# Local attention's score loop: another software pipelining of five steps over three engines

### Which function is being tuned?

```python
scores = jnp.einsum('bhqd,bhkd->bhqk', q, k) / jnp.sqrt(jnp.float32(D))
invalid = (col > row) | (row - col >= W)            # W = 32
scores = jnp.where(invalid, neg_inf, scores)
masked_attn = jnp.where(invalid, 0.0, jax.nn.softmax(scores, axis=-1))
gene_means = jnp.mean(jax.nn.sigmoid(masked_attn), axis=-1)
denom = gene_means + 0.5
sum_inv = jnp.sum(1.0 / denom, axis=2, keepdims=True)
fitness = 1.0 / (denom * sum_inv)
scores = scores + jnp.log(fitness)[..., None]
attn = jax.nn.softmax(scores, axis=-1)
out = jnp.einsum('bhqk,bhkd->bhqd', attn, v).transpose(0, 2, 1, 3).reshape(b, t, E)
```

### What does the change do?

ScalarE's turn m now does the score copy and the values of tile m+1, the exp of tile m, the tanh of tile m-2 and the output of tile m-3. TensorE's turn does the weighting of tile m-3 first, and then scores and values of tile m+1. GpSimd makes the probabilities ahead of the two cuts. VectorE's loop is as it was. The values have six buffers instead of four, all cleared once ahead of the loop.

```diff
+            N_VALUES = 6
-            values = [take((85 + 2 * i) * K, GW).rearrange("p (j c) -> p j c", j=4) for i in range(4)]
+            values = [take((85 + 2 * i) * K, GW).rearrange("p (j c) -> p j c", j=4) for i in range(N_VALUES)]
...
-            pool.memset(take(85 * K, 4 * GW), 0.0)
+            pool.memset(take(85 * K, N_VALUES * GW), 0.0)
...
-                for m in range(NT + 2):
-                    if m < NT:
-                        scores(m)
-                        new_values(m)
-                    if m >= 2:
-                        weighted_values(m - 2)
+                for m in range(-1, NT + 3):
+                    if 0 <= m - 3:
+                        weighted_values(m - 3)
+                    if m + 1 < NT:
+                        scores(m + 1)
+                        new_values(m + 1)
...
                     pool.wait_ge(s_turned, m + 1)
-                    own_pool(pool.tensor_tensor(former_t[m % 2], own_t[m % 2], on_all_x(former), ALU.mult))
-                    pool.tensor_tensor(own_t[m % 2], own_t[m % 2], on_all_x(own), ALU.mult).then_inc(s_cut, 1)
                     if m >= 2:
                         pool.wait_ge(s_summed, m - 1)
                     pool.tensor_tensor(prob[m % 2], score[m % 4], bcast(rl[:, m, :], W), ALU.mult).then_inc(s_prob, 1)
+                    own_pool(pool.tensor_tensor(former_t[m % 2], own_t[m % 2], on_all_x(former), ALU.mult))
+                    pool.tensor_tensor(own_t[m % 2], own_t[m % 2], on_all_x(own), ALU.mult).then_inc(s_cut, 1)
...
+                def values_kept(m):
...
+                    act.wait_ge(s_values, m + 1)
+                    if m >= N_VALUES:
+                        act.wait_ge(s_weighed, m - N_VALUES + 2)
...
+                for m in range(-1, NT + 3):
+                    if m + 1 < NT:
+                        former_half(m + 1)
+                        values_kept(m + 1)
+                    if 0 <= m < NT:
                         act.wait_ge(s_below, m + 1)
                         act.activation(score[m % 4], score[m % 4], ACT.Exp, scale=SC).then_inc(s_exp, 1)
-                    if 1 <= m <= NT:
-                        act.wait_ge(s_prob, m)
-                        act.activation(prob[(m - 1) % 2], prob[(m - 1) % 2], ACT.Tanh, scale=0.5).then_inc(s_tanh, 1)
-                    if m >= 2:
-                        act.wait_ge(s_weighed, m - 1)
-                        act.activation(ACC[:, m - 2, :], psum[:, 4 + m % 2, 0:D], ACT.Copy).then_inc(s_out, 1)
+                    if 0 <= m - 2 < NT:
+                        act.wait_ge(s_prob, m - 1)
+                        act.activation(prob[m % 2], prob[m % 2], ACT.Tanh, scale=0.5).then_inc(s_tanh, 1)
+                    if 0 <= m - 3:
+                        act.wait_ge(s_weighed, m - 2)
+                        act.activation(ACC[:, m - 3, :], psum[:, 4 + (m - 3) % 2, 0:D], ACT.Copy).then_inc(s_out, 1)
```

More of the change, by code:

```diff
@@ L905, in windowed_attention @@
             former_t, own_t = [wide(77 + 2 * i) for i in range(2)], [wide(81 + 2 * i) for i in range(2)]
-            values = [take((85 + 2 * i) * K, GW).rearrange("p (j c) -> p j c", j=4) for i in range(4)]
[L907 to L911, removed]
+            values = [take((85 + 2 * i) * K, GW).rearrange("p (j c) -> p j c", j=4) for i in range(N_VALUES)]
+            same_k, bias_v = take(97 * K, P), take(97 * K + P, D)[0:1, :]
+            bias_col = take(98 * K + 3 * W, 1)
+            turned_mask, former, own = (take(98 * K + W * k, W) for k in range(3))
+            fourfold = [take((99 + 2 * i) * K, GW).rearrange("p (j k w) -> p j k w", j=4, k=4) for i in range(2)]
             per_row = lambda k: take((104 + k) * K, NT * NH).rearrange("p (i x) -> p i x", i=NT)
@@ L963, in weighted_values @@
                                                    (former_t if former_one else own_t)[m % 2][:, 8 * r + 4 * A + j, :],
-                                                   heads_of(values[t // 4 % 4][:, t % 4, :], r, A), start=former_one, stop=not former_one,
+                                                   heads_of(values[t // 4 % N_VALUES][:, t % 4, :], r, A), start=former_one, stop=not former_one,
                                                    skip_group_check=True)
@@ new lines, in former_half @@
+                def former_half(m):
+                    if m >= 2:
+                        act.wait_ge(s_values, m - 1)
+                    rows = YT[:, m * P:(m + 1) * P].rearrange("p (j w) -> p j w", j=4)
+                    act.activation(fourfold[m % 2], rows.unsqueeze(2).broadcast_to([P, 4, 4, W]), ACT.Copy).then_inc(s_fourfold, 1)
+                    act.wait_ge(s_scored, m + 1)
+                    if m >= 4:
+                        act.wait_ge(s_prob, m - 3)
+                    act.activation(score[m % 4], both_halves(m)[:, :, 0:W], ACT.Copy).then_inc(s_first, 1)
@@ new lines, in values_kept @@
+                def values_kept(m):
+                    of_k = lambda t, k: t.rearrange("p j (A k x) -> p j A k x", A=2, k=4)[PARTS[k], :, :, k, :]
+                    act.wait_ge(s_values, m + 1)
+                    if m >= N_VALUES:
+                        act.wait_ge(s_weighed, m - N_VALUES + 2)
+                    for k in range(4):
+                        kept = act.activation(of_k(values[m % N_VALUES], k), of_k(psum[:, 6 + m % 2, :].rearrange("p (j c) -> p j c", j=4), k),
+                                              ACT.Copy)
+                    kept.then_inc(s_kept, 1)
```

### What does the profiler show before the change?

How to read it: one execution, slowest core, us unless ns; L and a number is a source line. 1 busy time by engine, 2 the same in 40 slices (tenths; PEclk the granted TensorE clock), 3 DMA queues, 4 the chain that set the end, 5 groups by cost and what they waited for, 6 DMA issues and landing times. The chain is left out here.

```text
span 1819.7 us, 36342 instructions
## 1 busy us (share of the span) xinstructions
PE 1245.1 (68%) x13313; PEld 630.3 (35%) x13313; DVE 1187.6 (65%) x3279; ACT 947.3 (52%) x1500; POOL 563.0 (31%) x1032
## 2 busy tenths in 40 slices
PE   2754433343766778898998663676678789988846
PEld 2743333243653212222223353445222222222336
DVE  4358344562576889998776245247788999887335
ACT  0227533321234558888787523024357688888622
POOL 2321233404675332023112333156433100111423
PEclk9977556656856889999998778676689999999869
DMA  9410000002100110000000036000000000000012
GB/s 240 96 41 1 2 1 2 2 12 64 56 1 1 68 33 2 1 1 2 3 2 2 18 104 172 1 2 1 1 1 2 2 1 2 1 2 1 13 40 81
DMA packets 59137, 49.01 MB, mean 27 GB/s; under 512 B 7105, under 2 KB 54194, under 8 KB 58610
## 3 DMA queue, kind: packets, MB, share of 16 engines
q1 hardware_dynamic: 53282, 35.84, 7.6%
q0 software_dynamic: 4736, 9.74, 1.6%
q10 hardware_dynamic: 944, 1.10, 0.2%
HBM read 32.72 MB, written 18.38 MB: 28 GB/s over the span
## 5 line engine op out<-in xcount | busy, mean ns | idle before, releaser
L1701 ACT ACTIVATE arena<-psum 128x1024 f32<-128x1024 f32 (+3 forms) x640 | 560.6, 897 | 186.4 <-PE psum L1594 174.9
L1753 DVE TENSOR_REDUCE arena<-psum 128x1 f32<-128x512 f32 x768 | 480.2, 684 | 66.7 <-PE psum L1584 62.9
L1610 PE MATMUL psum<-arena 128*9 128x256 f32 (+2 forms) x4352 | 346.4, 395 | 2.7 <-ACT arena L1701 1.8
L1584 PE MATMUL psum<-arena 64*128 64x512 bf16 (+3 forms) x1280 | 240.9, 372 | 121.6 <-DVE arena L1753 57.6
L1758 DVE CUSTOM_DVE_ANT_0 arena<-psum,wqkv 128x384 bf16<-128x384 f32 (+3 forms) x512 | 230.4, 487 | 78.1 <-PE psum L1584 76.9
L1594 PE MATMUL psum<-arena 64*128 64x512 bf16 (+3 forms) x1280 | 234.1, 363 | 19.4 <-ACT arena L1701 14.7
L1818 POOL TENSOR_SCALAR_AFFINE_SELECT arena<-arena 128x256 f32<-128x256 f32 x256 | 103.2, 407 | 319.6 <-ACT arena L1701 316.9
L1584 PEld LDWEIGHTS psum<-arena 64*128 64x128 bf16 x1280 | 64.0, 94 | 377.8 <-DVE arena L1753 199.8
L1610 PEld LDWEIGHTS psum<-arena 128*9 128x9 f32 x4352 | 67.5, 89 | 175.6 <-issue 132.5
L1796 POOL CAST arena<-arena 128x16 bf16<-128x16 f32 x64 | 16.3, 255 | 327.5 <-DVE arena L1764 325.3
L677 DVE TENSOR_SCALAR small<-psum,YT 128x128 f32<-128x128 f32 x168 | 50.6, 343 | 77.6 <-PE psum L587 76.9
(11 more groups left out here) (353 smaller groups left out, 2023.1 us busy)
## 6 DMA issues: line engine op xcount, KB each, us to landing
arena<-taps SPq DMA_DIRECT2D x8, 1024.0 KB, 11.2
big_w<-in_w SPq DMA_DIRECT2D x2, 2048.0 KB, 21.6
ACCn<-made_rows SPq DMA_DIRECT2D x16, 256.0 KB, 4.1
regions<-sorted_rows SPq DMA_DIRECT2D x5, 741.8 KB, 4.5
sorted_rows<-arena SPq DMA_DIRECT2D x2, 1483.5 KB, 15.0
ACCn<-regions SPq DMA_DIRECT2D x32, 64.5 KB, 1.8
w<-in_w SPq DMA_DIRECT2D x2, 1024.0 KB
ACCn<-sorted_rows SPq DMA_DIRECT2D x6, 258.0 KB, 3.8
```

What stands on the lines that cost most here:

```text
L1584: pe.matmul(psum[:, b, 0:w], plain_q[v % 2][rows, a, i * P:(i + 1) * P], keys[rows, 2 * hq + a, c * GW:c * GW + w], start=True, stop=True) ...
L1610: mm = pe.matmul(psum[32 * hh:32 * hh + 9, O_BANK, lo:hi], values[:, tile_of(v, j), 4 * hq + hh, :], prob[(t + hh // 2) % N_PROB][:, hh % ...
L1701: act.activation(prob[t % N_PROB][:, :, off:GW], both, ACT.Exp, scale=INV_SQRT_HD).then_inc(a_got, 1)
L1753: dve.tensor_reduce(place, bank[:, 0:w], AX.X, ALU.max).then_inc(a_max_got, 1)
```

### How fast was the old version?

| | us |
|---|---|
| median of 3 runs | 1834.03 |
| the profiled execution: its own time | 1820.98 |
| its span | 1819.7 |
| first and last mask copy of the loop (L984) start at | 200.5 and 346.4 |
| last tanh sum of the loop (L1004) ends at | 359.5 |
| memset of the values, 2048 columns (L918), ahead of the loop | 1.80 |
| ScalarE, one each: rows fourfold L1033, score copy L1037, exp L1047, tanh L1050, output L1053 | 0.62, 0.59, 0.63, 0.63, 0.28 |

### What was expected?

ScalarE's own order was to bound the loop at 5.3 us a tile: from 1834 us, 66 us saved over 15 intervals, less about 1.5 for the drain and 0.9 for the memset, gives 1767 us, 8 times in 10 between 1754 and 1783.

### Did it help?

Faster: a run takes 4.0% less time than it did.

The changed kernel took 1758.01 us (median of 4 runs, 1754.45 to 1759.08), and the kernel before, on the same chips, 1830.45 us. The ratio is 0.9601, 95% interval 0.9565 to 0.9637: 72 us less. The profiled execution of after has a span of 1755.9 us, and its own time was 1757.22.

The account below looks back on a forecast made before the run.

Parts of the forecast that it names:

- a ring of waits: Score loop: each tile goes round ScalarE, GpSimd and VectorE almost without overlap, 9.7 us on average; the change cuts this.
- The 15 intervals: Score loop, between the 16 mask copies: shrinking from 9.73 to 5.3 us each was to give 66 us.
- ScalarE's order: Score loop after the change: ScalarE's own sequence sets the pace, 5.45 us a tile at about half clock, taken as 5.3.
- neither is stretched: Score loop: GpSimd and VectorE run together without slowing, as near the loop's end before: cut 1.27 us, transpose 0.71.
- the lowest possible: Score loop: VectorE's 4.2 us with gaps stops the gain near 4.7 us a tile, even if the projection shrinks.
- The end of the stage: Drain behind the loop: loses about 1.5 us, because the last product goes ahead of the two cuts.
- The memset: Ahead of the loop: the longer clearing adds 0.9 us; its 2048 columns took 1.80 before.
- The other way: Score loop: reversed order makes a new ring, about 10.3 us a tile, 1845 us; slower by over 0.5% had chance 0.01.

### Why was the prediction right, and where a step of it missed?

The prediction was 1767 us (1754 to 1783), a gain of 67 from 1834.03; measured were 1758.01 us and a gain of 72 from 1830.45. The lower start, the median with one more run, is 3.6 of the 9 us between 1767 and 1758.

**The cause.** The forecast was that a ring of waits held the loop and that the change opens it. This is right. Before the change, one tile at a time went around a ring of waits: ScalarE's score copy, VectorE's mask and transpose, GpSimd's two cuts and product, ScalarE's tanh, and only then the next score copy. This took 9.73 us a tile on average (10.08 in the steady turns, where the prediction read 10.2) with no engine busy for more than 4.2 us of it. The change puts other tiles' work between those steps, and a tile costs 5.13 us. The 15 intervals of the loop account for 68.9 of the 72 us. This was forecast, and it is shown twice: with the later tanh and outputs alone put into the kernel before, the interval falls to 5.41 us and the kernel to 1766.47 us; with the tanh alone put back in the changed kernel, to one tile behind as it was before, it stays at 5.10 us and 1757.97 us. Neither distance of the tanh by itself is needed: the later tanh opens the ring without the running ahead, and the changed kernel stays open without the later tanh. What the running ahead brings without GpSimd's new order and the later outputs was not run.

**The new pace: right size, wrong engine.** The forecast took ScalarE's order as the bound: 5.45 us at a granted clock of about half (its terms add up to 5.43), 5.3 with some allowance. ScalarE's turn at that clock was sized well: in the trace of after it is 5.33 us where the projection of the values takes 2.05 us (exp at 239.39 and 244.72), and 4.42 where it takes 1.13 (exp at 244.72 and 249.14). But ScalarE isn't what ends last. VectorE is: it is busy 29.09 us of 30, waits for no other engine from 222 us to the last mask copy, and its mask copies follow each other at 5.12 to 5.13 us in most turns at either length of the projection. Where VectorE was relieved and ScalarE did bound, the mean was 4.87 us (without GpSimd's cuts), not 5.3. That the measured 5.13 lies near the forecast 5.3 is luck: ScalarE's pace was forecast too slow and VectorE's too fast, and the two errors met.

**The step that failed: "neither is stretched".** The forecast looked at one overlap near the end of the loop before, a cut of GpSimd (1.27 us) beside a transpose of VectorE (0.71 us), and took it for every pair. A transpose reads one tensor. The subtraction of the maximum reads two from the on-chip memory, as GpSimd's cuts do, and it and a cut exclude each other: it takes 1.52 us instead of 0.69, and the second cut 1.60 instead of 1.26. This lifted VectorE's floor from 4.3 to 5.12 us, where the forecast had 4.7 as the lowest possible (with the cuts ahead of the product, a turn of 4.29 us was measured). With the cuts left out, the subtraction took 0.69 us again. With the cuts ahead of the product, it started 0.05 us before a cut and took 0.69, and the cut took 1.77. The price in the whole kernel is small, because ScalarE stands close behind: without the cuts the interval is 4.87 us and the kernel 1755.37 us, not clearly apart from 1758.01. The trace of the kernel before held stretched pairs too: VectorE's instruction of 3.19 us beside GpSimd's long addition, and one of 1.76 us over 32 columns beside the memset.

The Trainium skill, "SBUF — State Buffer", section "Who interferes with whom", has this as a rule: a VectorE instruction with two inputs in SBUF contends with a GpSimd instruction that reads SBUF, one with at most one input outside its two-port modes doesn't, and issue order decides who blocks. This case's traces agree in all points that they touch: 0.69 us and 1.52 us for the same subtraction by who started first, and beside GpSimd's work an unstretched 0.71 us transpose and 0.69 us reduction.

**The end of the stage: too small.** The forecast gave 1.5 us for the product that now goes ahead of the cuts. The end of the stage became 3.7 us shorter: 1.8 us before the last tanh sum starts, which is where the forecast term lies, and 1.9 us that the forecast didn't have. The 1.9 are the same exclusion in another place: VectorE's first fitness instruction waited for GpSimd's 4.5 us addition of the bias and took 3.19 us; now the addition starts behind it, it waits for the last cut alone and takes 1.29 us. With the cuts put back ahead of the product, the end of the stage grew from 12.64 to 17.30 us, which ate the 4.3 us that the loop had gained: 1760.20 us.

**The memset** was forecast to cost 0.9 us and cost 0.86.

**The other way.** A new ring, with 1845 us, didn't form: no turn of the loop took longer than 6.24 us. By its own terms (15 intervals 0.57 us longer, one extra turn of 10.3, the memset) that case comes nearer 1854 than 1845; nothing hung on it.

### What carries over to other kernels?

When no engine is over half busy in a loop, look for the ring: for each engine, what ended its idle time, until the names repeat. One tile of distance at one place of the ring can be enough, and the others then bring little: here the tanh and outputs moved alone brought 63 us, and everything together 72. Once the ring is open, engines overlap that hardly did, so list which of their instructions read two tensors from the on-chip memory before taking their lone durations as the new floor (an instruction with one input was held up here too, the `tensor_scalar`); and look at which of the two starts first, since that one is not delayed.

### What did the runs show of the hardware?

An instruction that is kept waiting by the other engine is not shown as idle time; its own duration grows. VectorE's subtraction, started while GpSimd's cut ran, ended 0.54 us after the cut's end in the changed kernel. With the tanh and outputs later alone it met a later part of the cuts and took 1.06 us:

```profile
246.71 1.26 POOL L1020 TENSOR_TENSOR arena<-arena 128x512 f32<-128x512 f32 x1
...
247.46 1.06 DVE L991 TENSOR_TENSOR arena<-arena 128x512 f32<-128x512 f32 x1
247.93 1.50 POOL L1023 TENSOR_TENSOR arena<-arena 128x512 f32<-128x512 f32 x1
```

There the cut ends at 247.97 and the subtraction 0.55 us later, at 248.52. GpSimd's product, issued meanwhile, takes 1.50 us instead of 1.05. The length of the subtraction is thus a question of where it starts.

Two inputs alone don't make an instruction wait; they mattered where both were in SBUF, the on-chip memory that GpSimd reads. In after, VectorE did this one, with one input in PSUM, during GpSimd's long addition (292.23 to 296.79), and it took 0.42 us, as long as one of the same shape with GpSimd idle (L1083, at 299.15):

```profile
295.34 0.42 DVE L1077 TENSOR_TENSOR arena<-arena,psum 128x256 f32<-128x256 f32 x1 [0.68 <-PE psum L1107]
```

Small instructions suffer too. Beside GpSimd's memset of after, VectorE took 2.47 us over 32 columns, and the record ends just behind the memset (200.75 against 200.72):

```profile
198.06 2.66 POOL L919 MEMSET arena<- 128x3072 f32 x1 [16.67 <-ACTq L175]
198.28 2.47 DVE L926 TENSOR_SCALAR arena<-arena 128x32 f32<-128x32 f32 x1
```

This instruction has one tensor as input, and so has the fitness instruction that took 3.19 us behind the addition and 1.29 behind a cut. The same section of the Trainium skill says that `tensor_scalar` can run in a two-port mode, in which it contends with GpSimd; the traces agree with it: 2.47 us beside the memset, 3.19 beside the addition and 1.29 beside a cut, but 0.29 for the same kind and shape as the last two with GpSimd idle.
